# A queue that copies maxima ahead of its bulk transfers, and merged value products in a causal attention

## The edit

In SP's order for an attention, the second half's maxima of a group come ahead of the rows of a later group; one callback with two points in a group takes the place of two callbacks. Fills and expert weights are issued at both points, behind the maxima. The first two fronts and the sort run one group sooner, the reciprocal is taken at a third of a group, and the scatter of the first section keeps one transfer on its way. Steps of the first attention with at most 256 queries make one value product of full width instead of two.

```diff
-ON_WAY = (2, 2, 2)
+ON_WAY = (1, 2, 2)
-FRONT_GROUP = tuple(HG * q + 2 * HG - 1 for q in range(FIRST))
+FRONT_GROUP = tuple(HG * q + 2 * HG - (2 if q < JOINED else 1) for q in range(FIRST))
@@ attention_plan
+    products = []
+    for k, (_, _, c0, _, first, last) in enumerate(steps):
+        parts = PARTS if G - c0 > G // PARTS else 1
+        w = (G - c0) // parts
+        for part in range(parts):
+            products.append((PAIRS * k + (part if parts > 1 else PAIRS - 1), k, c0, part * w, w, first and part == 0,
+                             last and part == parts - 1))
-        v = u - BEHIND
-        order.append(("values", 0, v) if v >= 0 else ("values", -1, v + units))
+        for v, product in enumerate(products):
+            if (product[0] + BEHIND) % units == u:
+                order.append(("values", -((product[0] + BEHIND) // units), v))
@@ Attention
-            def sp(self, sp, between=None, before=None):
+            def sp(self, sp, between):
                 self.sp_maxima(sp, 0, 0)
-                for i in range(NG - 1):
-                    if before:
-                        before(i)
+                for i in range(NG):
                     for h in range(1, self.nh):
                         self.sp_maxima(sp, i, h)
-                    self.sp_maxima(sp, i + 1, 0)
-                    if i + QB < NG:
-                        sp.wait_ge(self.s["scores"], (i + 1) * self.ne)
-                        self.load(sp, i + QB)
-                    if between:
-                        between(i)
+                    if 0 < i <= NG - QB:
+                        sp.wait_ge(self.s["scores"], i * self.ne)
+                        self.load(sp, i - 1 + QB)
                     if i % HG == 0 and i:
                         self.load_sums(sp, i // HG - 1)
                     if i % HG == 1 and i > 1:
                         self.store_reciprocals(sp, i // HG - 1)
-                for h in range(1, self.nh):
-                    self.sp_maxima(sp, NG - 1, h)
+                    between(i, 0)
+                    if i + 1 < NG:
+                        self.sp_maxima(sp, i + 1, 0)
+                    between(i, 1)
@@ dve
-                        if what == "unit" and i % HG == 1 and i > 1 and n == self.nu * 2 // 3:
+                        if what == "unit" and i % HG == 1 and i > 1 and n == self.nu // 3:
                             self.reciprocals(dve, i // HG - 1)
@@ build
-        SCATTER_AT = ((0, 1, 0, 2), (0, 2, 2, 4), (1, 0, 4, 7), (1, 1, 7, 9), (1, 2, 9, 11), (2, 0, 11, 14), (2, 1, 14, ST))
+        SCATTER_AT = ((0, 1, 0, 1), (0, 2, 1, 3), (1, 0, 3, 6), (1, 2, 6, 8), (2, 0, 8, 11), (2, 2, 11, 13), (3, 0, 13, ST))
-        FILLS = -(-len(fills) // (FRONT_GROUP[0] - 3))
-        LATE_RUN, MADE_RUN = -(-len(late) // (NG - 2)), -(-len(made) // (NG - 4))
+        FILLS = -(-len(fills) // (2 * (FRONT_GROUP[0] - 1)))
+        LATE_RUN, MADE_RUN = -(-len(late) // (NG - 2)), -(-len(made) // (2 * (NG - 2 - FRONT_GROUP[0])))
-            def load_ahead(i):
-                for q in range(FIRST):
-                    if i == FRONT_GROUP[q] - 1:
-                        for k in range(HALVES):
-                            load_front(q, k)
-                if i == NG - 2:
+            def load_beside(i, point):
+                if point == 0 and i + 1 in FRONT_GROUP:
+                    for k in range(HALVES):
+                        load_front(FRONT_GROUP.index(i + 1), k)
+                place = 2 * i + point
+                if place == 0:
+                    sp.wait_ge(set_up, 2)
+                for to in fills[FILLS * place:FILLS * (place + 1)]:
+                    sp.dma_start(to, fill[:, 0:to.shape[1], :]).then_inc(zeroed, 16)
+                place -= 2 * FRONT_GROUP[0]
+                for to, src in made[MADE_RUN * place:MADE_RUN * (place + 1)] if place >= 0 else ():
+                    sp.dma_start(to, src).then_inc(rows_made, 16)
+                if (i, point) == (NG - 2, 1):
                     sp.wait_ge(mid["x_out"], 16 * GROUPS)
                     sp.wait_ge(rows_made, 16 * len(made))
                     for m in range(W_BUFS):
                         load_expert(m)
-            def load_after(i):
-                for to, src in made[MADE_RUN * i:MADE_RUN * (i + 1)]:
-                    sp.dma_start(to, src).then_inc(rows_made, 16)
-                if i == 1:
-                    sp.wait_ge(set_up, 2)
-                for to in fills[FILLS * (i - 1):FILLS * i] if i else ():
-                    sp.dma_start(to, fill[:, 0:to.shape[1], :]).then_inc(zeroed, 16)
-                if i == NG - 2:
+                if (i, point) == (NG - 1, 0):
                     for m in range(X_BUFS - 1):
                         load_rows(m)
-            attend[2].sp(sp, between=load_after, before=load_ahead)
+            attend[2].sp(sp, load_beside)
```

More of the change, by code:

```diff
@@ L131, in attention_plan @@
             x += 1
-        v = u - BEHIND
-        order.append(("values", 0, v) if v >= 0 else ("values", -1, v + units))
-    return chunks, steps, order
+        for v, product in enumerate(products):
+            if (product[0] + BEHIND) % units == u:
+                order.append(("values", -((product[0] + BEHIND) // units), v))
+    return chunks, steps, products, order
 def build(nc, t, out):
@@ L432, in __init__ @@
                 self.causal = a == 1
-                self.chunks, self.steps, self.order = attention_plan(self.causal)
+                self.chunks, self.steps, self.products, self.order = attention_plan(self.causal)
                 self.nc, self.ns = len(self.chunks), len(self.steps)
                 self.ne = HG * self.ns
-                self.nv = PARTS * self.ns
+                self.nv = len(self.products)
+                self.through = [sum(x[1] <= k for x in self.products) for k in range(self.ns)]
                 self.nu = PAIRS * self.ns
@@ L624, in values @@
                 def values(i, v):
-                    k, part = divmod(v, PARTS)
-                    qh, kt, c0, masked, first, last_kt = self.steps[k]
+                    _, k, c0, c1, w, start, stop = self.products[v]
+                    qh, kt, _, masked, *_ = self.steps[k]
                     e = i * self.ne + HG * k
@@ L632, in values @@
                         pe.wait_ge(s["v_in"], i + 1)
-                    if first and part == 0 and i + qh:
+                    if start and i + qh:
                         pe.wait_ge(s["sums"], HALVES * i + qh)
-                    w = (G - c0) // PARTS
                     for j in range(HG):
-                        last = pe.matmul(bank[7][32 * j:32 * j + 32, c0 + part * w:c0 + (part + 1) * w],
+                        last = pe.matmul(bank[7][32 * j:32 * j + 32, c0 + c1:c0 + c1 + w],
                                          v_ones[i % QB][:, kt, j, :],
-                                         prob_slots[:, (e + j) % RING, part * w:(part + 1) * w],
-                                         start=first and part == 0, stop=last_kt and part == PARTS - 1)
+                                         prob_slots[:, (e + j) % RING, c1:c1 + w], start=start, stop=stop)
                     last.then_inc(s["values"], 1)
@@ L714, in unit @@
                         if e >= RING:
-                            act.wait_ge(s["values"], PARTS * ((e - RING) // HG + 1))
+                            before, k = divmod((e - RING) // HG, self.ns)
+                            act.wait_ge(s["values"], before * self.nv + self.through[k])
                         act.activation(prob_slots[:, e % RING, 0:width], self.ring_bank("exp", e)[:, 0:width],
@@ L719, in sums @@
                 def sums(i, u):
[L720 to L725, removed]
+                    lasts = [(v, x) for v, x in enumerate(self.products) if x[6] and (x[0] + BEHIND) % self.nu == u]
+                    if not lasts:
+                        return
+                    (v, (unit, k, *_)), = lasts
+                    qh = self.steps[k][0]
+                    i -= (unit + BEHIND) // self.nu
+                    if i < 0:
                         return
@@ L998, in _, with load_late @@
                         sp.dma_start(to, src).then_inc(loaded_masks, 16)
-            def load_late(i):
+            def load_late(i, point):
+                if point:
+                    return
                 for to, src in late[LATE_RUN * i:LATE_RUN * (i + 1)]:
                     sp.dma_start(to, src).then_inc(loaded_late, 16)
-            attend[1].sp(sp, between=load_late)
+            attend[1].sp(sp, load_late)
             def load_heads(n):
```

## What the kernel has to compute

```python
x = x + attn(layernorm(x))          # causal: softmax(where(causal, qk / sqrt(8), -inf)) @ v, @ Wo, then gelu MLP
x = x + ffn(layernorm(x))
# ffn:
scores = einsum('bhqd,bhkd->bhqk', q, k) / sqrt(HD)
ao = einsum('bhqk,bhkd->bhqd', softmax(scores), v)
x1 = layernorm(x + ao @ Wo + bo)
topk_p, topk_i = top_k(softmax(x1 @ Wg + bg), 2)        # normalised into comb
y = gelu(x1 @ W1[e] + b1[e]) @ W2[e] + b2[e]
out = layernorm(x1 + sum_e comb[e] * y[e])
```

## The kernel as it stood

| | |
|---|---|
| time, median of 3 | 1666.42 us (1662.81 to 1668.36) |
| profiled execution | 1656.38 us, span 1654.5 us |
| busy PE / DVE / ACT / POOL | 1426.7 / 1228.3 / 1141.7 / 493.5 us |
| 110 to 525 us (first attention) | PE 405.78 of 415.00 us, clock 0.98 |
| 700 to 960 us (second attention, its start) | PE 241.22 of 260.00 us, clock 0.92 |
| 960 to 1180 us | PE 203.28 of 220.00 us, clock 0.96 |
| 1180 to 1395 us (its end) | PE 196.84 of 215.00 us, clock 0.95 |
| 1395 to 1654 us (experts, tail) | PE 185.37 of 259.00 us, clock 0.85 |

### One profiled run, no edit

One profiled execution on the slowest core, in us unless ns is written; L12 is line 12 of the kernel. 1 busy time (PEld: TensorE's weight loads), 2 busy tenths in 40 slices (PEclk: granted clock), 3 DMA queues, 4 the chain that ended last, 5 costly groups with the idle time before them and its releaser, 6 DMA issues.

```text
span 1654.5 us, 37493 instructions
## 1 busy us (share of the span) xinstructions
PE 1426.7 (86%) x13953; PEld 619.8 (37%) x13953; DVE 1228.3 (74%) x1862; ACT 1141.7 (69%) x2373; POOL 493.5 (30%) x850
## 2 busy tenths in 40 slices
PE   5679999999998888499888989998989899899940
PEld 2324444444434554022222223222322225889840
DVE  6788888888872565799888889998998884342434
ACT  7628888888886555189887877997878877434421
POOL 5413343333334564101000003100223332342455
PEclk9959999999999999599998999999999999999975
DMA  4612211212113443301223221112001311778941
GB/s 135 201 69 73 71 57 53 70 47 74 60 40 104 116 128 121 109 12 60 110 112 117 102 88 42 42 49 87 29 34 53 129 46 35 236 212 252 279 122 57
DMA packets 130548, 158.34 MB, mean 96 GB/s; under 512 B 17600, under 2 KB 103616, under 8 KB 130112
## 3 DMA queue, kind: packets, MB, share of 16 engines
q1 hardware_dynamic: 121152, 130.78, 25.2%
q0 software_dynamic: 9216, 25.18, 4.4%
HBM read 90.90 MB, written 68.96 MB: 97 GB/s over the span
## 4 chain that ended last, share of the span: by engine, by line
PE 40%; DVE 7%; DMA 6%; issue 5%; SPq 4%; POOL 3%; ACT 2%; POOLq 0%; ACTq 0%; DVEq 0%
PE bank L637 13%; PE banks L621 8%; PE banks L594 5%; DVE row_max L672 5%; PE banks L1529 5%; PE banks L1519 5%; DMA q_work<-max_T 2%; POOL probs L1338 2%; DMA qk_parts<-parts 1%; DMA reciprocals<-sums_rcp 1%; SPq L499 1%; SPq L529 1%; ACT o_sums L730 1%; DMA sorted_in<-v_all,slots 1%; PE banks L1510 1%
## 5 line engine op out<-in xcount | busy, mean ns | idle before, releaser
L672 DVE TENSOR_REDUCE row_max<-banks 128x2 f32<-128x1024 f32 (+3 forms) x896 | 940.6, 1105 | 116.9 <-PE banks L594 82.2
L716 ACT ACTIVATE probs<-banks 128x512 f32<-128x512 f32 (+3 forms) x1792 | 872.9, 553 | 178.3 <-PE banks L621 158.4
L637 PE MATMUL bank<-probs,v_ones 128*32 128x256 f32 (+3 forms) x7168 | 546.0, 377 | 9.6 <-ACT o_sums L730 7.8
L594 PE MATMUL banks<-k_work,q_work 48*128 48x512 bf16 (+3 forms) x1792 | 370.1, 379 | 55.2 <-DVE row_max L672 40.0
L621 PE MATMUL banks<-q_work,k_work 51*128 51x512 bf16 (+3 forms) x1792 | 385.7, 374 | 31.0 <-DMA q_work<-max_T 26.5
L621 PEld LDWEIGHTS banks<-q_work,k_work 51*128 51x128 bf16 x1792 | 107.1, 93 | 399.8 <-ACT probs L716 300.8
L637 PEld LDWEIGHTS bank<-probs,v_ones 128*32 128x32 f32 x7168 | 144.4, 109 | 285.0 <-ACT probs L716 167.4
L756 POOL DMA_DIRECT2D heads_out<-o_sums x64 | 36.5, 570 | 482.9 <-ACT o_sums L730 482.9
L2097 ACT ACTIVATE rope<-banks,expert 128x256 f32<-128x256 f32 x184 | 72.2, 475 | 113.1 <-PE banks L1519 98.8
L777 POOL TENSOR_SCALAR_AFFINE_SELECT probs<-probs 128x256 f32<-128x256 f32 x256 | 104.1, 411 | 124.7 <-ACT probs L716 124.1
L594 PEld LDWEIGHTS banks<-k_work,q_work 48*128 48x128 bf16 x1792 | 91.0, 96 | 95.8 <-DVE row_max L672 73.5
(11 more groups left out here) (195 smaller groups left out, 1062.4 us busy)
## 6 DMA issues: line engine op xcount, KB each, us to landing
expert<-expert_rows SPq DMA_DIRECT2D x46, 578.0 KB
qk_parts<-parts SPq DMA_DIRECT2D x64, 256.0 KB, 3.4
heads_out<-o_sums POOLq DMA_DIRECT2D x64, 256.0 KB, 3.8
sorted_in<-front SPq DMA_DIRECT2D x21, 512.0 KB, 6.1
q_work<-qk_parts SPq DMA_DIRECT2D x64, 128.0 KB
k_work<-qk_parts SPq DMA_DIRECT2D x64, 128.0 KB
parts<-sorted_in SPq DMA_DIRECT2D x46, 128.0 KB
q_work<-qk_parts SPq DMA_DIRECT2D x64, 64.0 KB
```

The source lines that it names most:

```text
L594: last = pe.matmul(to[:, par, 0:width], q[r:r + M0, pair, qt * P:(qt + 1) * P], k[r:r + M0, pair, kh * G:kh * G + width], start=True, stop ...
L637: last = pe.matmul(bank[7][32 * j:32 * j + 32, c0 + part * w:c0 + (part + 1) * w], v_ones[i % QB][:, kt, j, :], prob_slots[:, (e + j) % RI ...
L672: dve.tensor_reduce(self.row_max[:, qt * self.nh // NQT, :, pair, qt % (NQT // self.nh), kh], self.buf_of("chunk", g, c)[:, :, 0:width], A ...
L716: act.activation(prob_slots[:, e % RING, 0:width], self.ring_bank("exp", e)[:, 0:width], ACT.Exp, scale=SCALE).then_inc(s["exps"], 1)
```

## A guess before measuring

The prediction took TensorE to bound both attentions. From 1666 us it took 31 us for waits and fronts and 9 us for merged products, and added 4 us for the scatter: 1630 us, range 1614 to 1649.

## Timing with the edit

The edit saved 1.7% of the run time.

The changed kernel takes 1637.01 us (median of 4, 1634.01 to 1640.06) beside 1667.39 us before: ratio 0.9826, 95% interval 0.9803 to 0.9848. The direction and the range of the prediction hold; three of the four terms of its sum do not.

The account below looks back on a forecast made before the run.

Parts of the forecast that it names:

- The price of a wait: Second attention: a half group with a wait takes 25.06 us against 18.85 us, 6.2 us more; six such places, about 37 us.
- Why those waits go: Second attention: maxima issued first, three fills at a time, next maxima half a group away; four waits go, about 25 us.
- the way to slower that the prediction feared: Second attention: three fills still delay the next maxima by 6.2 us, in eight places instead of four; 1686 us; chance slower 0.04.
- The fronts, 6 us: Second attention, two fronts: the reciprocals' wait moves ahead of the next group's first maxima; half the price remains, 6 of 12 us go.
- The merged products, 9 us: First attention: one value product for two saves 0.21 us a step, 13 us in 64 steps, of which 9 us counted.
- The scatter, 4 us lost: Second attention: one scatter transfer on its way shares GpSimd's queue with the maxima's parts, which already delay TensorE 5.3 us; adds 4 us.

## Review

### Why the prediction held in sum, and where its steps failed

The main cause of the 30 us: in four half groups of the second attention TensorE no longer waits for the maxima's transfer behind SP's bulk transfers, the zero fills of 512 KB each above all. A half group is the stretch between two turns of the maxima by TensorE. The eleven half groups that hold these four took 232.98 us before and 207.64 us after, 25.3 us less.

**The price of a wait, right.** The prediction took a disturbed half group (25.06 us) less an undisturbed one (18.85 us) as the price of a wait, more than the wait itself, and counted 25 us for four. Measured: 25.3 us.

**Why those waits go, right as a whole and not in its first part.** The prediction put the order first (second half's maxima ahead of rows and fills), and beside it half the fills at a time and half a group until the next maxima. It did not count the expert weights, which the change moves to later groups. With the order alone in the kernel before, the wait moved to the next maxima: three half groups took 22.29 to 23.54 us instead of about 25, and the kernel 1667.12 us beside 1664.54 (this edit also delayed the sums, which made two other half groups 16.4 us longer). With the maxima put behind again in most groups of the changed kernel it took 1635.28 us, no slower.

Over these runs the loss follows the space between the issue of the last bulk transfer and that of the maxima, and less the amount. The space was at most 1.5 us before, with five or six fills and weights, and each of the four half groups lost 5.9 to 7.4 us. It was 1.65 to 2.2 us with the order alone, and 3.4 to 4.7 us were lost; 3.2 to 4.6 us with three fills at a time in the old order, and 0.4 to 1.4 us lost; 4.4 to 4.6 us with six fills in the new order and the weights elsewhere, and 0.8 to 0.9 us lost; 8.3 us in the changed kernel, and nothing lost. At the same space of 4.6 us six fills cost 0.9 us and three 0.4. So the way to slower that the prediction feared, three fills that delay the next maxima as six did, did not come: these half groups took 18.85 us. The order by itself took the loss in three places from 19.8 to 12.1 us; it does no more because it lengthens the stretch for SP's work by little: from the first of the rows to the maxima it was 14.1 us (778.31 to 792.39), and with the order alone 15.75 us (794.76 to 810.51). The first of these stood in SP's timeline of the kernel before.

Halving the fills alone gave 1646.80 beside 1663.53 us, the larger of the two parts tried alone. With the fills halved and the weights elsewhere either order will do, and with the weights elsewhere and the new order six fills will do; the weights moved alone were not tried.

The Trainium skill, "DMA: Bandwidth & Descriptors", section "Queues, rings and completion order", says that SP's transfers share one ring on each of the DMA engines and that an engine takes descriptors in ring order. The traces agree: the last of four transfers of 3 KB each landed 7.3 us after its issue right behind six fills, 5.4 us after it with 1.65 us between, and 2.8 us after it behind loads of 256 KB. The packets of the first of these cases, 48 of 256 bytes in the recorded trace, came out in three runs of 16, at 796.7, 800.4 and 801.1 us, and the transfer landed at 802.20; in the changed kernel they came in four runs of 12 from 814.8 to 817.1 us, the first 1.4 us after the first issue began (813.36).

**The fronts, 6 us, right at one of two.** A front is the output projection and router of a quarter of the tokens, run inside the second attention. The prediction let 3 us go at each of two. Counted as the time of its half groups over 18.85 us each, the first front cost 17.7 us before and 12.6 us after, and the second 21.9 and 24.3 us: 5.1 us were won and 2.4 us lost, though the second varies by as much (20.4 to 24.3 us in the five traces with the fronts at their new places). As forecast, the wait for the reciprocals now stands ahead of the next group's first maxima, and two waits of 1.2 and 3.5 us are left. The chain of waits after, 1079 to 1101 us, shows the second: the reciprocals' 8.35 us, the front's loads and two weights come before the maxima.

```profile
1079.98 8.35 DMA reciprocals<-sums_rcp
...
1093.58 0.64 SPq L1137
...
1094.26 0.83 SPq L539
...
1096.69 2.76 DMA q_work<-max_T
```

**The merged products, 9 us, wrong.** The prediction took TensorE to bound this attention, and held that its saving must count as it hardly waits there. The times of eight products that it worked with (0.43, 0.32 and 0.64 us) are not in the rows that it cites, which give means of 285, 231 and 391 ns for one; they are those of TensorE's timeline. And TensorE does save its time: its busy time from 110 to 525 us fell by 9.67 us. But the group's period did not fall; it went from 25.43 to 25.52 us, and with the products split again it went back to 25.43 us and the kernel took 1637.88 us beside 1637.01. Over 14 groups the merge cost some 2 us (356.0 to 356.4 us in four traces with split products, 357.9 to 358.0 in four with merged ones). TensorE and ScalarE each have one order of work and feed each other: where a step has no product in its first unit, TensorE comes sooner to the next scores and finds their bank not yet read by ScalarE; its products wait more often for ScalarE's copy of the sums, too. PE's waits of the first attention, 115 to 520 us, show it. Before:

```profile
PE banks L621 <- ACT probs L716: 1.5, 2, 1.2
PE bank L637 <- ACT o_sums L730: 0.7, 2, 0.5
```

After:

```profile
PE banks L628 <- ACT probs L722: 9.6, 32, 1.2
PE bank L643 <- ACT o_sums L737: 3.0, 14, 0.5
```

These waits took back 10.4 us (9.6 + 3.0 - 1.5 - 0.7). ScalarE is full through the wide steps, in its timeline from 300 to 326 us with 17 exponentials in 9.09 us without a gap, in the kernel before:

```profile
302.74 9.09 ACT L716 ACTIVATE probs<-banks 128x512 f32<-128x512 f32 x17
```

and after:

```profile
305.41 9.09 ACT L722 ACTIVATE probs<-banks 128x512 f32<-128x512 f32 x17
```

That the merge wins nothing is shown by the traces with and without it; that the coupling is the reason is read from the waits, and no run took it away.

**The scatter, 4 us lost, sized too small.** With two transfers on their way again the changed kernel took 1622.94 us, 12 to 15 us less than two variants with one at a time on the same chip (1635.28 us with the maxima behind again, 1637.88 us with the products split). GpSimd waits for every landing, 2.25 us in quiet stretches and 5.5 to 6.2 us in four that follow or meet SP's rows and weights (chain of waits after, 1202 to 1275 us), so a burst of six takes from 1213.06 to 1233.77 us instead of 1207.86 to 1216.28, and the maxima's parts come late. The prediction named this mechanism, and counted no landing times. The Trainium skill, "DMA: Bandwidth & Descriptors", section "Anatomy of one DMA — SWDGE (gpsimd) path", gives about 2.0 us as the fixed cost of a transfer that GpSimd issues; the 2.25 us of the quiet landings agree.

So the sum was 31 + 9 - 4 = 36 us, and what came was 30 us, well inside the range. That it came so near is in part luck: the fills gave what was counted, but the fronts gave about half, the products nothing, and the scatter cost more, and about 9 us of the 30 are in no term, as the traced executions differ by 21.3 us only. The last stretch, with the second front, the sort and the scatter, took 249.64 us before, 256.63 us after and 243.13 us (1092.61 to 1335.74) with two scatters on their way. It also varies from trace to trace with its code unchanged (252.9 to 261.5 us with one on its way), so the 12 to 15 us of the times are the surer size; whether the scatter's new places, or fronts and sort a group sooner, win anything was not tried.

### What to carry to other kernels

For a small transfer that an engine waits for, look in the queue's timeline at what was issued just ahead of it and how long before: widen the space to the last bulk transfer, by smaller portions, by moving bulk work to quiet groups, or by order; order alone may only choose who waits. Before a saving on the busiest engine is counted, ask which other in-order engine it hands work to and takes banks from; a busy share of 98% does not say that the other is not full at the same time. Where one engine's order also holds critical work, waiting there for each landing costs the landing time at each item, and that time grows beside other transfers.

### What was not expected of the hardware

The prediction read from the rows that a wait costs more than its length, and not why: a lower clock follows. In the kernel before, TensorE stood idle for 4.37 us until 802.25 us. In the next 4.1 us it ran at a granted clock of 0.50, and then at 1.00; by its timeline eight value products took 1.08 us in the first stretch and 0.64 in the second. The half group with this wait ran at a mean of 0.86, the next one at 1.00. Busy time of the engines in these stretches (us, PE, PEld, DVE, ACT, POOL, clock, DMA share, GB/s):

```profile
802.20:806.30 4.10, 4.05 (x26) 0.76 (x28) 2.23 (x2) 2.17 (x4) 0.00 (x0) 0.50 0.00 0
806.30:812.00 5.70, 5.43 (x56) 1.37 (x60) 4.82 (x5) 4.97 (x10) 0.56 (x1) 1.00 0.13 49
```

```profile
791.25:816.32 25.07, 20.43 (x196) 4.80 (x194) 18.75 (x18) 17.91 (x35) 1.39 (x5) 0.86 0.25 96
816.32:835.16 18.84, 18.57 (x196) 4.70 (x194) 18.45 (x18) 17.90 (x35) 1.81 (x6) 1.00 0.36 136
```

In the changed kernel the same half group of a front took 24.25 us at the first front and 27.21 us at the second, with almost the same instructions; the clock was 0.93 and 0.81.

```profile
949.32:973.57 24.25, 23.33 (x219) 7.72 (x218) 20.87 (x29) 19.33 (x37) 10.11 (x17) 0.93 0.20 67
1117.81:1145.02 27.21, 26.28 (x220) 8.01 (x218) 21.34 (x29) 19.34 (x37) 10.08 (x17) 0.81 0.17 60
```

So of the two levels, 1.2 and 2.4 GHz, the products of 1.08 us ran at the lower one. The Trainium skill, "TensorE: Matmul & The Clock Gate", section "What's actually happening", says that the clock has these two states and that a busy engine gets the higher; the fall after a wait agrees.
